# First layer's output gate: one Silu activation in place of a tanh and a VectorE product

## The edit

The gate is written by one Silu activation of ScalarE straight from the bank, and ScalarE frees the bank `g`. VectorE's product for it and its wait for the tanh go. The gate now holds the silu itself, and `wo` is added to `x` with factor 1. The plan of the banks keeps its order and its places; only the owner of `g` changes.

```diff
--- before.py
+++ after.py
@@ -151,7 +151,7 @@
 
     p = norm("a") + turn("s", "maa") + turn("v", *[f"mix{f}" for f in MIX_ORDER]) + turn("s", "K0", "dec1", "k", "dec2", "v", "r0")
     p += turn("v", *[f"vb{n}" for n in range(4)]) + turn("s", "r1") + turn("v", *[f"vb{n}" for n in range(4, S0)])
-    p += turn("s", "K1") + turn("v", "g", "bonus") + turn("s", "K2") + turn("v", "y0") + turn("s", "V0", "V1") + turn("v", "y1", "var")
+    p += turn("s", "K1", "g") + turn("v", "bonus") + turn("s", "K2") + turn("v", "y0") + turn("s", "V0", "V1") + turn("v", "y1", "var")
     p += turn("s", "K3") + turn("v", "rs") + turn("s", "K4") + tokens("wo") + turn("s", "V2", "K5") + norm("f")
     p += turn("s", "V3") + turn("v", "kk") + turn("s", "rr") + tokens("fv") + turn("s", "K6", "V4", "K7")
     p += norm("b", (6, 2)) + fill('b', 3) + tokens("ao", (4, 5), "s") + norm("c", (6, 2)) + tokens("co", (4, 5), "s") + norm("d", (6, 1))
@@ -899,7 +899,7 @@
             receptance_out(1)
             act_part(s, "K1")
             bank = turns.wait_full(s, "g")
-            s.activation(gate, two(bank), ACT.Tanh, scale=0.5).then_inc(S("gate_tanh"), 1)
+            turns.done(s.activation(gate, two(bank), ACT.Silu), "g")
             act_part(s, "K2")
             s.wait_ge(*turns.emptied("g"))
             s.wait_ge(*turns.filled("bonus"))
@@ -1001,9 +1001,6 @@
             for i in range(S0 // 2):
                 outer(S0 // 2 + i)
                 read(0, i)
-            bank = turns.wait_full(v, "g")
-            v.wait_ge(S("gate_tanh"), 1)
-            turns.done(v.scalar_tensor_tensor(out=gate, in0=gate, scalar=1.0, in1=two(bank), op0=ALU.add, op1=ALU.mult), "g")
             bank = turns.wait_full(v, "bonus")
             turns.done(v.tensor_tensor(bv, two(bank), rkvw["v"], ALU.mult), "bonus")
             v.wait_ge(*turns.emptied(f"vb{S0 - 1}"))
@@ -1032,7 +1029,7 @@
             turns.done(v.tensor_tensor(zc, two(bank), cg, ALU.mult), "rs")
             v.wait_ge(*turns.emptied("rs"))
             v.tensor_tensor(z, zc, gate_b, ALU.add).then_inc(S("z"), 1)
-            dve_norm(v, "f", residual(v, "wo", 0.5))
+            dve_norm(v, "f", residual(v, "wo"))
             shifted(v, "f", fs, fsx, 0)
             blend(v, xk, fsx, fs, 'a_ffn_maa_k', "xk_in")
             blend(v, xr, fsx, fs, 'a_ffn_maa_r', "xr_in")
```

## What the kernel has to compute

```python
def _L0_xattn_ref(x, state, ...):
    ...
    r = (x5[:, :, 3] @ Wr.T).reshape(b, l, H, S)
    k = (x5[:, :, 0] @ Wk.T).reshape(b, l, H, S)
    v = (x5[:, :, 2] @ Wv.T).reshape(b, l, H, S)
    g = jax.nn.silu(x5[:, :, 4] @ Wg.T)
    ...
    def step(s, rkvw):
        r_t, k_t, v_t, w_t = rkvw
        a = k_t[:, :, :, None] * v_t[:, :, None, :]
        out = jnp.einsum('bhk,bhkd->bhd', r_t, u * a + s)
        return (a + w_t[:, :, :, None] * s, out)
    ...
    m = jnp.mean(a4, axis=-1, keepdims=True)
    var = jnp.mean((a4 - m) ** 2, axis=-1, keepdims=True)
    att = ((a4 - m) * jax.lax.rsqrt(var + EPS)).reshape(b, l, E) * gn_w + gn_b
    x = x + att * g @ Wo.T
    ...
```

## Where the time went without the edit

| | before |
|---|---|
| median of 3 runs | 376.31 us (376.15 to 376.57) |
| the profiled execution | 376.94 us |
| its span, slowest core | 375.0 us (all cores 373.3 to 375.0) |
| granted TensorE clock, all cores | 1.0 of full speed |
| TensorE busy | 365.6 us, 97% |
| VectorE busy | 209.8 us, 56% |
| ScalarE busy | 193.3 us, 52% |
| GpSimd busy | 141.7 us, 38% |
| chain that ended last | TensorE 86%, VectorE 8%, issue 2%, ScalarE 2% |

### Its profile

The page is one execution under the profiler, slowest core; times in us unless marked ns, Lnnn a source line. Parts: engine busy times, 40 slices in busy tenths (PEclk is TensorE's granted clock), DMA queues, the critical chain, the costliest instruction groups (busy, mean ns, idle before and its releaser), DMA issues.

```text
span 375.0 us, 6837 instructions; the slowest of 8 cores (373.3 to 375.0 us)
## 1 busy us (share of the span) xinstructions
PE 365.6 (97%) x2454; PEld 309.7 (83%) x2454; DVE 209.8 (56%) x542; ACT 193.3 (52%) x477; POOL 141.7 (38%) x172
## 2 busy tenths in 40 slices
PE   7999999999999999999999999999999999999997
PEld 5588878988878788698889999877899998886776
DVE  4589946549855798220345565634565555128930
ACT  2331524338972689352456655542755652527833
POOL 2230023435622434260436675543567764000010
PEclk9999999999999999999999999999999999999999
DMA  7998820833120030009996000046000000000000
GB/s 181 293 306 224 296 80 33 252 86 86 59 58 28 16 125 3 2 0 300 303 334 241 0 3 0 2 133 232 0 3 1 2 0 2 0 0 2 3 2 14
DMA packets 9525, 34.73 MB, mean 93 GB/s; under 512 B 1074, under 2 KB 2452, under 8 KB 7444
## 3 DMA queue, kind: packets, MB, share of 16 engines
q1 hardware_dynamic: 9492, 34.30, 29.4%
HBM read 34.16 MB, written 0.13 MB: 91 GB/s over the span
## 4 chain that ended last, share of the span: by engine, by line
PE 86%; DVE 8%; issue 2%; ACT 2%; DMA 1%; POOL 0%; SPq 0%; ACTq 0%; DVEq 0%
PE ps L392 7%; PE ps L1604 7%; PE ps L1584 7%; PE ps L1615 6%; PE ps L643 5%; PE ps L1565 5%; PE ps L1595 4%; PE ps L620 3%; PE ps L369 3%; DVE z_a L1369 3%; PE ps L1141 2%; PE ps L2005 2%; PE ps L1193 2%; PE ps L793 2%; PE ps L1155 2%
## 5 line engine op out<-in xcount | busy, mean ns | idle before, releaser
L1802 POOL TENSOR_TENSOR z_a<-z_a,z_w 128x512 f32<-128x512 f32 x32 | 33.2, 1039 | 45.0 <-DVE z_w L1736 45.0
L599 POOL TENSOR_TENSOR w_lo<-z_s,w_hi 128x512 fp32r<-128x512 f32 x22 | 28.1, 1278 | 35.3 <-DVE z_a L983 24.9
L1670 ACT ACTIVATE z_a<-ps,z_w 128x257 f32<-128x257 f32 x64 | 29.9, 472 | 18.3 <-DVE z_w L1728 18.3
L1679 ACT ACTIVATE z_a<-ps 128x512 f32<-128x512 f32 x32 | 19.1, 598 | 30.1 <-PE ps L1595 30.1
L1584 PE MATMUL ps<-kv_zone,z_w 128*128 128x257 f32 x128 | 33.2, 382 | 0.2
L1604 PE MATMUL ps<-z_a,kv_zone 128*128 128x256 f32 x128 | 33.0, 380 | 0.0
L1746 DVE TENSOR_SCALAR w_hi<-ps,cols 128x256 fp32r<-128x256 f32 x32 | 15.5, 484 | 27.5 <-PE ps L1604 27.5
L1728 DVE TENSOR_REDUCE z_w<-ps 128x2 f32<-128x514 f32 x32 | 22.1, 692 | 13.5 <-PE ps L1584 13.5
L1278 ACT ACTIVATE z_a<-z_a 128x256 f32<-128x256 f32 x64 | 27.8, 500 | 0.7 <-DVE z_a L1369 0.5
L1584 PEld LDWEIGHTS ps<-kv_zone,z_w 128*128 128x128 f32 x128 | 22.0, 190 | 2.8 <-DVE z_w L1719 1.0
L1360 DVE SCALAR_TENSOR_TENSOR ps<-ps,z_a 128x512 f32<-128x512 f32 x32 | 21.1, 694 | 5.2 <-PE ps L1141 5.2
(11 more groups left out here) (272 smaller groups left out, 922.2 us busy)
## 6 DMA issues: line engine op xcount, KB each, us to landing
z_s<-wkv_dram SPq DMA_DIRECT2D x32, 256.0 KB, 4.0
z_a<-w_dram SPq DMA_DIRECT2D x2, 1024.0 KB, 12.2
z_w<-w_dram SPq DMA_DIRECT2D x2, 1024.0 KB, 7.6
z_s<-wq_dram SPq DMA_DIRECT2D x1, 2048.0 KB, 9.9
z_a<-wo_dram SPq DMA_DIRECT2D x1, 2048.0 KB, 18.3
z_a<-wq_dram SPq DMA_DIRECT2D x1, 2048.0 KB, 14.5
z_w<-wo_dram SPq DMA_DIRECT2D x1, 2048.0 KB, 20.5
z_a<-fc_dram SPq DMA_DIRECT2D x2, 1024.0 KB, 23.9
```

Source lines behind the costliest of these rows:

```text
L599: eng.tensor_tensor(w_lo[:, c], src, w_hi[:, c].bitcast(F32), ALU.subtract).then_inc(S("kv_lo"), 1)
L1670: m = s.activation(pr[h % 2][:, q, :], ps[:, 2 * (h % 2) + q, 0:KEYS], ACT.Exp, bias=small["neg"][h % 2][:, q:q + 1], accum_out=small["sum ...
L1802: g.tensor_tensor(part, part, wide(small["inv"][h % 2], 2, [P, TC, T]), ALU.mult).then_inc(S("l2_norm"), 1)
```

## Measured

Run time stayed within half a per cent, down by 0.18%.

| | before | after |
|---|---|---|
| median of 20 runs each, measured together | 376.57 us | 375.86 us |
| lowest run | 376.15 us | 375.62 us |
| ratio after to before, 95% interval | | 0.9982 (0.9976 to 0.9989) |
| spans of the eight cores, profiled execution | 373.3 to 375.0 us | 372.8 to 373.7 us |
| VectorE instructions | 542 | 541 |

The kernel became faster by 0.18%, which is 0.7 us (0.4 to 0.9 us by the interval). The 20 runs of the kernel before have a median of 376.57 us, 0.26 us above the 376.31 us of the three earlier runs. A few disturbed runs of both kernels are left out of the ratio.

A forecast was written before the change was run, and what follows sets the result against it. The prediction took TensorE to bound the kernel where the change acts, able to use only 0.11 us of VectorE's freed time. Its sum was 376.31 - 0.11 = 376.2 us, with a range of 375.6 to 376.9 us.

The forecast's parts named there:

- the forecast band of 0.2%: Whole kernel: time within 0.2% of the kernel before, chance 0.83; faster by more 0.10, slower by more 0.07.
- The gate's product runs where VectorE has no gap: On VectorE: without the 0.68 us gate product, the bonus product, scans and reads can start some 0.6 us earlier.
- TensorE can use only 0.11 us of it: TensorE, first matmul on the second y bank: only the 0.11 us of issue at 42.66 us can be gained.
- Everything else in the stage is TensorE's own work: TensorE before the variance matmuls at 49.74 us: all but the 0.11 us of issue is its own work.
- The Silu costs one table load: On ScalarE: Silu takes about tanh's 0.60 us; a possible 1.28 us load ends 0.14 us behind tanh's old start, off path.
- The strongest way to the slow side: ScalarE: second 1.28 us load before the square at 42.71 us; some 0.8 us comes through, 377.1 us; slower by over 0.2%: 0.07.
- The factor at the residual costs nothing: At the residual: changing the factor from 0.5 to 1 keeps the same instruction and costs nothing.
- the gate's bank coming free earlier helps nobody: Gate's bank: it comes free earlier without gain, as TensorE shows no wait for a bank.

## Looking back

### Why the prediction was right about the path and too low on the size

The measured time, 375.86 us, fell within the forecast range of 375.6 to 376.9 us, and the ratio of 0.9982 within the forecast band of 0.2%. The mechanism was named, VectorE's reads coming earlier for a TensorE that bounds the kernel, but its gain was mis-sized: 0.11 us was forecast, and 0.58 us is what the stage gave. That the time was met in spite of this owes something to luck and to the width of the range. The sum began from 376.31 us, while the kernel before took 376.57 us when measured beside the changed one; the measured fall of 0.71 us from 376.31 us would have ended at 375.60 us, the very edge of the range. The interval of the ratio, 0.9976 to 0.9989, reaches beyond the band of 0.2% too.

**The main cause.** The change took one product of 0.68 us off VectorE, and what follows on that engine starts some 0.60 us earlier. TensorE had been following VectorE's reads (its products with the receptance, which TensorE sums) in the stage between the last matmuls of bank `y0` and the variance matmuls, and this stage went from 9.17 to 8.58 us on every core. With a product of the same size put back and the Silu kept, it took 9.17 or 9.18 us again, with no gain in the cores' median span (374.1 us, as before). With the tanh kept and the product left out it took 8.57 or 8.58 us, and the median span was 373.5 us.

**The gate's product runs where VectorE has no gap, so the scans and reads move up by 0.6 us.** Right: operations of this size start 0.60 us apart.

**TensorE can use only 0.11 us of it, as the chain of work that ended last has only this one break in the stage.** This is the step that failed: the term of 0.11 us measured 0.58 us. It was read from a piece named `issue`, and the rest of TensorE's waiting isn't shown as waiting. It lies in the weight loads, which start late when the product they wait for isn't ready, and then in the length of the matmul group behind them. The groups of four matmuls on VectorE's reads took 1.10 and 1.00 us before, 0.86 and 0.87 us after; the group of eight took 1.92 us, 1.81 us after, and 1.73 us with almost no bonus product ahead of it. The late starts add up to 0.35 + 0.13 + 0.20 = 0.68 us before and 0.08 us after. A read that ended at 42.63 us, 0.03 us ahead of the end of TensorE's work at 42.66 us, cost 0.34 us all the same: 0.11 us of `issue` and 0.23 us of length. The chain before held the clue: eight matmuls of the same line took 1.73 us at 37.98 us, ahead of the stage, so four should have taken 0.87 us and not 1.10 us. TensorE could not make up for a late first group either: before the change VectorE starts a read every 1.88 or 1.89 us, and TensorE left alone needs 1.70 us from group to group, so it waits for each read again.

The Trainium skill, in "TensorE: Matmul & The Clock Gate", section "Step-by-step: what each phase is for", says that TensorE pulls weight loads ahead of matmuls in flight while the matmuls themselves stay in order. The trace agrees: in the changed kernel the load for the first group starts at 41.56 us, 0.27 us ahead of the group's turn at 41.83 us in the chain. In the kernel before, this load starts at 42.74 us, only 0.03 us ahead of its group at 42.77 us; the lost head start of 0.24 us is what the group is longer by, 1.10 - 0.86 us.

**Everything else in the stage is TensorE's own work.** Nearly so after the change, not before it. Half of the gate product put back on VectorE, with the Silu kept, made the stage 0.33 us longer, one for one with VectorE. The bonus product cut to one column freed a further 0.54 us of VectorE and brought only 0.08 us. So the change took 0.58 us of the 0.67 us that were to be had from VectorE here.

**The Silu costs one table load, which is off the path.** Right, with its size: 1.28 us, nearly all of it in ScalarE's idle time, and the Silu takes the tanh's 0.60 us. It starts 0.17 us later behind the gate's matmuls than the tanh did (0.14 us was forecast), ahead of 5.27 us of waiting. The kernel with the tanh kept and the product left out has no such load and had the same stage. The Trainium skill, in "ScalarE: Activation LUTs", section "What ACT_TABLE_LOAD costs", gives 1283 ns for the load and about 1380 ns of drain with every switch. The first figure agrees with the 1.28 us of the trace; of the second nothing is seen here, as the load begins at 32.62 us, 0.02 us behind the eviction's end, and the Silu at 33.91 us, 0.01 us behind the load's.

**The strongest way to the slow side was a second load ahead of the square.** It did not come: the square starts at 41.88 us, before the operation ahead of it ends (41.48 + 0.50 = 41.98 us), and only the square-root load is behind it.

**The factor at the residual costs nothing, and the gate's bank coming free earlier helps nobody.** Right as far as the traces can tell: from the variance matmuls to the end the cores take 325.2 to 325.5 us in both kernels, and the bank's next user, the matmuls of `K3` just ahead of the variance, start at 48.88 us in the kernel before, some 10 us behind the end of the gate product at 38.86 us. The factor was not tested by itself.

### What to carry to other kernels

Where TensorE works on another engine's results, an empty list of waits doesn't mean slack. Compare the length of the same matmul group where its input is surely early and where it is just in time, and compare how far behind the load ahead of it each weight load starts: in this kernel a result that came just as TensorE was free cost 0.34 us. Time taken from the other engine was worth its full length here until that lateness was used up (0.67 us of the stage), and nothing behind it.

A change that swaps a function and drops an operation should be priced as two. Here all of the gain was the dropped VectorE operation, and the new function was free: its table load of 1.28 us fell into idle time. What it would cost on a busy ScalarE was not tested.

### What the runs showed of the hardware that was not expected

- A matmul group whose input is ready 0.03 us ahead of its turn starts with a late weight load and loses 0.34 us, of which the chain shows only 0.11 us as `issue`; the remaining 0.23 us is in the group's length.
- VectorE's products of 128x512 last 0.68 us each but start 0.60 us apart, so removing one frees 0.60 us of VectorE (the stage lost 0.59 us); half of one (0.42 us long) is worth 0.33 us on both engines.
- The cores of one execution start their steady work up to 1.65 us apart in the profile before (the last `y0` matmuls at 38.93 us on the earliest core and 40.58 us on the slowest), while the stages behind agree within 0.02 us. In the profiled run with the gate product put back, three cores began at 41.90 to 41.97 us and the other five at 39.12 to 39.75 us; that run took 378.40 us against a median of 376.64 us, with the same stage of 9.17 or 9.18 us on all of them. A change of half a microsecond is better measured by a stage than by the whole time.
